# GpSimd multiplies the first layer's probabilities by their inverse sums; the first norm goes tile by tile

## The chip, the cores and the metric

One Trainium2 chip, eight cores. Each core computes two of the sixteen batch entries with the same program, and no core waits for another. The metric is the device time of the slowest core in microseconds (us). The names of the engines are those of the profile: PE is TensorE (matmuls), PEld its weight loads, DVE is VectorE, ACT is ScalarE, POOL is GpSimd, SP is SyncE, which only issues DMAs here.

## The reference, cut to what matters

```
x  = L0_attn_x                                   # 16 x 512 x 128
xn = layernorm(x)
# layer 0: 16 heads, causal, softmax
q, k, v = einsum(xn, Q), einsum(xn, K), einsum(xn, V)          # 64 wide, per head
att = where(causal, q @ k.T / 64, -inf)
p   = softmax(att)                               # exp(att - max) / sum
z   = sum over heads of W @ (p @ v)
x   = x + z + ffn(xn)                            # int8-like weights times 1/127, silu gate, 384 hidden
# layer 1
xn = layernorm(x)
x  = x + rotary_attention(xn) + top2_of_8_experts(xn)
```

The division `exp / sum` of layer 0 is the operation that moves in this case, and `xn = layernorm(x)` of the first batch entry is the one that is cut into tiles.

## The kernel before, in words

A batch entry has 512 rows, which are NB = 4 tiles of 128 rows on the partitions. Layer 0 runs over 16 units `u` (two batch entries times eight pairs of heads). A unit has two heads, j = 0 and 1; the head's number is g = 2u + j, from 0 to 31. For each head the scores are four causal blocks: row block i (128 rows) has (i + 1) x 128 columns, so a head's probabilities are 128 x 128, 128 x 256, 128 x 384 and 128 x 512, 1280 columns in all. Float products are made of three f16 products of a high and a low half, so each weight and each activation is split: a copy to f16 (`hi`) and the rest (`lo`).

The course of a head in layer 0, with the lines of the profile:

- PE projects queries and keys (L693 in unit 0, L700 later); ACT and DVE split them into halves (L825, L833 and L909, L914); SP moves the halves by DMA into the layout of the scores (L985, L986, not in unit 0).
- PE makes the scores (L736, and L738 adds the causal mask). DVE takes each row's negated maximum (L923), ACT the exponential with the row's sum (L842).
- DVE inverts the sums (L929) and multiplies the four blocks by them in place (L933); this is `Attention0.normalise`, which ends by raising `prob_ready`.
- PE waits for `prob_ready`, then transposes the ten 128 x 128 blocks (L754, `turn`). ACT copies them out (L853); PE weighs the values (L766); ACT and DVE split the result (L861, L938); PE projects it (L779); DVE adds it to x (L946).

Every engine runs its own list in the order in which the code writes it; only semaphores tie them. `vector_units`, `scalar_units` and `tensor_units` write the lists of layer 0. On DVE a unit reads: maxima of head j = 0, low halves of the next unit, (add), normalise head 0, maxima of head 1, low halves, (low half of y), normalise head 1. PE turns head (u, 0) late in unit u, behind the scores of head (u, 1) and the values of unit u - 1, and head (u, 1) in unit u + 1, behind the scores of (u + 1, 0) and the output projection of unit u - 1. `beside` is the class that fits the gated network of layer 0 and the start of layer 1 into gaps of these lists.

GpSimd has no part in a head. It splits weights (`Weights.split`, L480 and L482, and `split_pieces`, L391 and L393), does part of the gated network (L1270 to L1276), normalises the second batch entry's rows (L578), and rotates the queries of layer 1 (L1862 to L1885). Each piece of that work waits for a count of `prob_ready` that a table or an argument gives, so it starts when DVE has ended the multiplication of a given head:

```python
    BEFORE_SPLIT = {"w0": 1, "w": 2, "qk2": 3, "qk3": 4, "ffn": 6}
    BEFORE_PIECE = (12, 14, 16, 17, 18, 19, 20, 21, 23, 24, 25, 26)
```

The program starts with warm-up matmuls on PE, `WARM_UP = (56, 24)`: 56 ahead of the transposes of the first normalised rows and 24 behind them (L168). SP loads x of the first batch entry in one DMA (L405), waits for it, and then issues the other loads. DVE takes the statistics of all four tiles, computes 1/sqrt in 15 dependent steps (`Norm.step`), multiplies the four tiles (L578), PE transposes them into one bank (L585), ACT copies the high half (L590) and DVE the low half (L595), 512 columns each; then the first projections (L693) may start.

## Time and profile before

| | us |
|---|---|
| median of 3 runs (394.53 to 395.72) | 394.88 |
| the profiled execution | 394.68 |
| its span on the slowest core (core 0; all cores 390.7 to 392.5) | 392.5 |
| PE busy, share of the span | 364.9, 93% |
| DVE busy | 296.6, 76% |
| ACT busy | 278.7, 71% |
| POOL busy | 144.2, 37% |

Layer 0 fills the span from the start to about 191 us, layer 1 the rest. All times in this document are counted from the start of the span. The chain of waits is the list of instructions, followed back from the last one, each of which released the next; the timeline lists an engine's instructions in order of time, with the idle time ahead of each in brackets. A busy PE is not PE at its peak, since matmuls overlap: the distance between two starts says more than a duration.

### The profile page before, as it was taken

What the parts mean: (1) busy time and instruction counts of PE and PEld (TensorE: products, weight loads), DVE (VectorE), ACT (ScalarE), POOL (GpSimd) and SP (SyncE); (2) the same over time, 40 slices, a digit from 0 to 9 for tenths busy, and PEclk for the clock granted to TensorE, in tenths of its full rate; (3) what the DMA queues carried; (4) which work ended last, traced back from release to release, by engine and by line L of the source; (5) the groups of instructions that cost most, each with busy time, mean ns of one, the idle gap of its engine ahead of it and who ended that gap; (6) DMA issues with size and microseconds to landing.
All of it is one profiled execution on the core that took longest, in us unless ns stands there. A gap on an engine that the chain in (4) does not pass through costs nothing.

```text
span 392.5 us, 8456 instructions; the slowest of 8 cores (390.7 to 392.5 us)
## 1 busy us (share of the span) xinstructions
PE 364.9 (93%) x2978; PEld 212.4 (54%) x2978; DVE 296.6 (76%) x735; ACT 278.7 (71%) x637; POOL 144.2 (37%) x185
## 2 busy tenths in 40 slices
PE   5889999999999999999978797999999999999995
PEld 5546666676667667766635242333333326666663
DVE  3488898778887988887599979997677515565656
ACT  1359798999887889888746665767676765656562
POOL 5513443155331373453280656010000004565651
PEclk9699999999999999999999999999999999999999
DMA  5615555645444253331000000000000000001000
GB/s 132 196 43 121 126 135 129 134 114 126 109 106 108 52 117 81 67 82 42 2 0 2 0 2 2 1 0 2 0 3 0 2 0 2 3 0 29 2 2 27
DMA packets 15209, 20.57 MB, mean 52 GB/s; under 512 B 2752, under 2 KB 9152, under 8 KB 15168
## 3 DMA queue, kind: packets, MB, share of 16 engines
q1 hardware_dynamic: 15024, 19.78, 21.2%
q8 instruction: 24, 0.39, 0.5%
q10 hardware_dynamic: 144, 0.26, 0.4%
q14 instruction: 17, 0.14, 0.2%
HBM read 7.71 MB, written 0.52 MB: 21 GB/s over the span
## 4 chain that ended last, share of the span: by engine, by line
PE 69%; DVE 19%; ACT 4%; DMA 3%; issue 2%; SPq 2%; DVEq 0%; ACTq 0%
PE psum L1018 12%; PE psum L754 7%; DVE at_neg_max L1759 7%; PE psum L736 7%; PE psum L766 6%; PE psum L1571 6%; PE psum L1545 6%; PE psum L1029 5%; PE psum L1558 4%; PE psum L700 3%; PE psum L714 2%; PE psum L779 2%; DVE at_neg_max L923 2%; DVE at_prob L933 2%; ACT at_prob L842 2%
## 5 line engine op out<-in xcount | busy, mean ns | idle before, releaser
L1759 DVE TENSOR_REDUCE at_neg_max<-psum 128x1 f32<-128x512 f32 x128 | 83.4, 684 | 15.7 <-PE psum L1545 15.6
L1710 ACT ACTIVATE at_probT<-psum 128x1024 f32<-128x1024 f32 x64 | 62.6, 1022 | 28.4 <-PE psum L1558 28.0
L842 ACT ACTIVATE at_prob<-psum,at_neg_max 128x512 f32<-128x512 f32 (+3 forms) x128 | 65.8, 527 | 18.2 <-DVE at_neg_max L923 18.1
L923 DVE TENSOR_REDUCE at_neg_max<-psum 128x1 f32<-128x512 f32 (+3 forms) x128 | 53.8, 481 | 6.0 <-PE psum L738 5.8
L1545 PE MATMUL psum<-keys,qT 128*128 128x512 f16 x128 | 46.8, 384 | 8.4 <-DVE at_neg_max L1759 7.3
L1085 POOL TENSOR_TENSOR hidden_lo<-product,hidden_hi 128x512 f16<-128x512 f32 x33 | 37.6, 1160 | 39.4 <-ACT hidden_hi L1074 39.2
L736 PE MATMUL psum<-at_key,at_query 128*128 128x128 f16 (+7 forms) x256 | 46.1, 299 | 1.0 <-DMA at_key<-at_halves 0.7
L853 ACT ACTIVATE at_probT<-psum 128x512 f32<-128x512 f32 (+3 forms) x128 | 45.9, 464 | 0.2
L754 PE MATMUL psum<-ident,at_prob 128*128 128x128 f32 x320 | 41.4, 276 | 1.0 <-DVE at_prob L933 0.8
L933 DVE TENSOR_SCALAR at_prob<-at_prob,at_inv_total 128x128 f32<-128x128 f32 (+3 forms) x128 | 41.4, 386 | 1.1
L1558 PE MATMUL psum<-at_qmT,keys 128*128 128x512 f16 x128 | 37.8, 380 | 2.1 <-ACT at_qmT L1677 1.1
L766 PE MATMUL psum<-at_probT,at_val 128*64 128x512 f32 (+3 forms) x256 | 38.0, 439 | 0.5 <-ACT at_probT L853 0.4
L1545 PEld LDWEIGHTS psum<-keys,qT 128*128 128x128 f16 x128 | 11.5, 96 | 48.6 <-DVE at_neg_max L1759 43.9
L754 PEld LDWEIGHTS psum<-ident,at_prob 128*128 128x128 f32 x320 | 34.4, 141 | 4.1 <-issue 2.8
L1092 DVE TENSOR_TENSOR product<-act_gate,psum 128x512 f32<-128x512 f32 x35 | 24.0, 686 | 13.4 <-PE psum L1018 8.5
L1571 PE MATMUL psum<-at_probT,val 128*32 128x512 f32 x256 | 33.5, 603 | 0.0
L1055 ACT ACTIVATE act_gate<-psum 128x512 f32<-128x512 f32 x32 | 19.1, 597 | 18.8 <-PE psum L1018 18.6
L766 PEld LDWEIGHTS psum<-at_probT,at_val 128*64 128x64 f32 x256 | 17.0, 136 | 21.3 <-issue 16.9
L738 PE MATMUL psum<-causal,identb 128*128 128x128 bf16 x128 | 26.6, 220 | 0.0
L736 PEld LDWEIGHTS psum<-at_key,at_query 128*128 128x128 f16 (+1 forms) x256 | 20.1, 98 | 12.0 <-issue 1.1
L842 ACT ACTIVATION_READ_ACCUMULATOR at_prob<-psum,at_neg_max 128x1 f32 x128 | 26.1, 204 | 0.0
L1114 DVE SCALAR_TENSOR_TENSOR x<-psum,dense_w,x 128x128 f32<-128x128 f32 x64 | 18.0, 343 | 8.6 <-PE psum L1029 8.4
(240 smaller groups left out, 791.7 us busy)
## 6 DMA issues: line engine op xcount, KB each, us to landing
at_key<-at_halves SPq DMA_DIRECT2D x60, 128.0 KB, 2.4
at_query<-at_halves SPq DMA_DIRECT2D x60, 64.0 KB, 2.0
loaded_moe<-in_moe SPq DMA_DIRECT2D x4, 512.0 KB, 4.6
loaded_moe_down<-in_moe_down SPq DMA_DIRECT2D x2, 512.0 KB, 4.5
keys<-in_keys SPq DMA_DIRECT2D x4, 256.0 KB, 3.3
loaded_qk<-in_qk SPq DMA_DIRECT2D x3, 256.0 KB, 10.1
x<-in_L_attn_x SPq DMA_DIRECT2D x2, 256.0 KB, 7.1
loaded_v<-in_v SPq DMA_DIRECT2D x1, 512.0 KB, 3.5
```

What stands on the lines that cost most here:

```text
L736: pe.matmul(self.place[i], query[:, i * P:(i + 1) * P], key[:, 0:(i + 1) * P], start=n == 0, stop=False)
L754: mm = pe.transpose(bank[:, at + (i - kb) * P:at + (i - kb + 1) * P], self.prob[j][i][:, kb * P:(kb + 1) * P], self.c.ident[:, :])
L766: mm = pe.matmul(self.mix_bank[j * DQ:(j + 1) * DQ, kb * P:SEQ], self.val[:, kb, j * DQ:(j + 1) * DQ], self.probT[j][kb][:, :], start=kb = ...
L842: op = act.activation(self.prob[j][i][:, :], self.place[i], ACT.Exp, bias=self.neg_max[j][:, i:i + 1], accum_out=self.total[j][:, i:i + 1])
L923: op = dve.tensor_reduce(self.neg_max[j][:, i:i + 1], self.place[i], AX_X, ALU.max, negate=True)
L933: op = dve.tensor_scalar(prob, prob, self.inv_total[j][:, i:i + 1], None, ALU.mult)
L1018: mm = pe.matmul(bank, self.weights[w][:, e, m, k * P:(k + 1) * P], x[a], start=n == 0, stop=n == 2)
L1545: pe.matmul(self.max_bank[n % 2], self.qT[:, g, t * P:(t + 1) * P], self.c.keys[:, s, 0, :], start=True, stop=True).then_inc(self.max_scor ...
L1558: mm = pe.matmul(self.s_bank[half][:, n * SEQ:(n + 1) * SEQ], self.c.keys[:, s, 1, key * P:(key + 1) * P], self.qmT[group % 2][:, :], star ...
L1571: mm = pe.matmul(self.y_bank[s * STRIP:(s + 1) * STRIP, :], self.val[:, key, g * GH + s, :], self.probT[group % 2][:, s, key, :], start=ke ...
L1710: act.activation(self.probT[group % 2][:, s, 2 * half:2 * half + 2, :].rearrange("p k t -> p (k t)"), self.s_bank[half], ACT.Exp, scale=RO ...
L1759: dve.tensor_reduce(self.neg_max[group % 2][:, t, s:s + 1], self.max_bank[n % 2], AX_X, ALU.max, negate=True).then_inc(self.max_done, 1)
```

## The change

What it does:

- `Attention0.normalise` goes from DVE to GpSimd. DVE keeps the reciprocal (`invert`); GpSimd waits for `sums_inverted` and multiplies the four blocks, each by a column of `inv_total` (one value per partition) and by 1.0.
- GpSimd's list in layer 0 becomes a loop over the 32 heads: normalise head g, then `gpsimd_behind(g)`, a table of the work that it did before. The waits for counts of `prob_ready` (`BEFORE_SPLIT`, `BEFORE_PIECE`, `between`) are gone; what a piece starts behind is now its place in the list.
- x of the first batch entry comes in four DMAs, one per tile, each with its own semaphore; the statistics wait tile by tile, PE's transposes too (`first_turn`, into two banks), and the split of the transposed rows goes by two halves of 256 columns (`first_high`, `first_low`).
- The first guess of 1/sqrt takes one instruction instead of two (`ROOT = 4 + 1`), in all three norms that use it.
- `WARM_UP` is (88, 14).

The engines' lists, at the places the prediction speaks of. First GpSimd at the start of layer 0, behind the split of the value weights; `at_prob_0` to `at_prob_3` are the four blocks of a head, `W` the output weights, `QK` the query and key weights. Before:

```order
L480 TENSOR_SCALAR QK_hi<-loaded_qk 128x512 [waits w_qk1_loaded]
L482 TENSOR_TENSOR QK_lo<-loaded_qk,QK_hi 128x512 [waits w_pool_hi]
L480 TENSOR_SCALAR W_hi<-loaded_w 128x512 [waits at0_prob_ready,w_w_loaded]
L482 TENSOR_TENSOR W_lo<-loaded_w,W_hi 128x512 [waits w_pool_hi]
L480 TENSOR_SCALAR W_hi<-loaded_w 128x512 [waits at0_prob_ready,w_w_loaded]
L482 TENSOR_TENSOR W_lo<-loaded_w,W_hi 128x512 [waits w_pool_hi]
```

The same place now (heads 0 and 1):

```order
L545 TENSOR_SCALAR QK_hi<-loaded_qk 128x512 [waits w_qk1_loaded]
L550 TENSOR_TENSOR QK_lo<-loaded_qk,QK_hi 128x512 [waits w_pool_hi]
L1038 TENSOR_SCALAR at_prob_0<-at_prob_0,at_inv_total 128x128 [waits at0_sums_inverted]
L1038 TENSOR_SCALAR at_prob_1<-at_prob_1,at_inv_total 128x256
L1038 TENSOR_SCALAR at_prob_2<-at_prob_2,at_inv_total 128x384
L1038 TENSOR_SCALAR at_prob_3<-at_prob_3,at_inv_total 128x512
L545 TENSOR_SCALAR W_hi<-loaded_w 128x512 [waits w_w_loaded]
L550 TENSOR_TENSOR W_lo<-loaded_w,W_hi 128x512 [waits w_pool_hi]
L545 TENSOR_SCALAR W_hi<-loaded_w 128x512 [waits w_w_loaded]
L1038 TENSOR_SCALAR at_prob_0<-at_prob_0,at_inv_total 128x128 [waits at0_sums_inverted]
```

The four multiplications of a head stand ahead of each piece, and three pieces of weight work lie between head 0 and head 1.

GpSimd in the middle of layer 0, where the gated network runs beside the heads (`act_gate` is the gate's curve, `hidden` its product's halves, `moe` the experts' weights). Before:

```order
L1270 TENSOR_SCALAR act_gate<-act_gate 128x512 [waits beside_gate_taken]
L1272 TENSOR_TENSOR act_gate<-act_gate 128x512 [waits beside_curve_raised]
L1274 TENSOR_SCALAR hidden_0_hi<-product 128x512 [waits beside_product_ready]
L1276 TENSOR_TENSOR hidden_0_lo<-product,hidden_0_hi 128x512 [waits beside_hi_done]
L391 TENSOR_SCALAR moe_hi<-loaded_moe 128x512 [waits at0_prob_ready,w_moe0_loaded]
L393 TENSOR_TENSOR moe_lo<-loaded_moe,moe_hi 128x512 [waits w_piece_hi]
```

Now, from head 10's last block on to head 11:

```order
L1038 TENSOR_SCALAR at_prob_3<-at_prob_3,at_inv_total 128x512
L1372 TENSOR_SCALAR act_gate<-act_gate 128x512 [waits beside_gate_taken]
L1374 TENSOR_TENSOR act_gate<-act_gate 128x512 [waits beside_curve_raised]
L454 TENSOR_SCALAR moe_hi<-loaded_moe 128x512 [waits w_moe1_loaded]
L1038 TENSOR_SCALAR at_prob_0<-at_prob_0,at_inv_total 128x128 [waits at0_sums_inverted]
L1038 TENSOR_SCALAR at_prob_1<-at_prob_1,at_inv_total 128x256
L1038 TENSOR_SCALAR at_prob_2<-at_prob_2,at_inv_total 128x384
L1038 TENSOR_SCALAR at_prob_3<-at_prob_3,at_inv_total 128x512
L1379 TENSOR_SCALAR hidden_0_hi<-product 128x512 [waits beside_product_ready]
L1381 TENSOR_TENSOR hidden_0_lo<-product,hidden_0_hi 128x512 [waits beside_hi_done]
L459 TENSOR_TENSOR moe_lo<-loaded_moe,moe_hi 128x512 [waits w_piece_made]
```

The gate's curve now stands behind head 10's multiplication, and the product's halves behind head 11's.

DVE in unit 0, behind the second batch entry's statistics (`norm_`). Before:

```order
L539 TENSOR_SCALAR norm_t<-norm_t 128x4
L929 RECIPROCAL at_inv_total<-at_total 128x4 [waits at0_exp_done]
L933 TENSOR_SCALAR at_prob_0<-at_prob_0,at_inv_total 128x128 [waits at0_sums_inverted]
L933 TENSOR_SCALAR at_prob_1<-at_prob_1,at_inv_total 128x256
L933 TENSOR_SCALAR at_prob_2<-at_prob_2,at_inv_total 128x384
L933 TENSOR_SCALAR at_prob_3<-at_prob_3,at_inv_total 128x512
L923 TENSOR_REDUCE at_neg_max<-psum 128x1 [waits at0_s_ready] x2
```

Now:

```order
L611 TENSOR_TENSOR norm_means<-norm_stats 128x4 [waits norm0_chain]
L612 TENSOR_TENSOR norm_t<-norm_stats 128x4
L617 TENSOR_SCALAR norm_t<-norm_t 128x4
L1031 RECIPROCAL at_inv_total<-at_total 128x4 [waits at0_exp_done]
L1025 TENSOR_REDUCE at_neg_max<-psum 128x1 [waits at0_s_ready] x2
```

The next head's maxima follow the reciprocal at once.

The diff, cut to its core:

```diff
-WARM_UP = (56, 24)
+WARM_UP = (88, 14)
...
             warm_up(nc, c, pe, WARM_UP[0])
-            norm0.turn(pe, 0).then_inc(norm0.turned, 1)
+            norm0.first_turn(pe)
             warm_up(nc, c, pe, WARM_UP[1])
...
             pool.wait_ge(norm0.lo_done, 1)
-            w.split(pool, 0, w.FFN)
-            pool.wait_ge(at0.prob_ready, 5)
-            norm0.normalise(pool, 1)
-            w.split(pool, w.FFN, len(w.rest))
-            beside.gpsimd(pool)
-            w.split_pieces(pool, 2, 8)
-            c.norm1.newton(pool, 0)
-            c.norm1.normalise(pool, 0)
-            w.split_pieces(pool, 8, 12)
-            at1.gpsimd_first(pool)
+            w.split(pool, 0, 2)
+            for g in range(2 * UNITS):
+                at0.normalise(pool, g)
+                gpsimd_behind(pool, c, g)
...
+def gpsimd_behind(pool, c, g):
+
+    w, norm0, norm1, beside, at1 = c.weights, c.norm0, c.norm1, c.beside, c.attention1
+    if g == 0:
+        w.split(pool, 2, 3)
+        w.high(pool, 3)
+    elif g == 1:
+        w.low(pool, 3)
+        w.high(pool, 4)
...
+    elif g == 8:
+        w.split_piece(pool, 0)
+        w.piece_high(pool, 1)
+    elif g == 9:
+        w.piece_low(pool, 1)
+        w.split_piece(pool, 2)
+    elif g in (10, 12, 14):
+        k = (g - 10) // 2
+        beside.raise_gate(pool, k)
+        w.piece_high(pool, 3 + k)
+    elif g in (11, 13, 15):
+        k = (g - 11) // 2
+        beside.split_hidden(pool, k)
+        w.piece_low(pool, 3 + k)
...
+    elif g == 21:
+        norm1.newton(pool, 0)
+    elif g == 22:
+        norm1.normalise(pool, 0, range(0, 3))
+    elif g == 23:
+        norm1.normalise(pool, 0, range(3, NB))
+    elif g == 26:
+        w.wait_constants(pool)
+        pool.wait_ge(at1.cleared, 2)
+        pool.wait_ge(beside.queries_taken, 1)
+        at1.turn_parts(pool, 0, H, at1.rotating, 0)
...
-        sp.dma_start(c.x[:, 0:NB, :], x[:, 0:NB, :]).then_inc(self.x_loaded[0], 16)
-        sp.wait_ge(self.x_loaded[0], 16)
+        for t in range(NB):
+            sp.dma_start(c.x[:, t, :], x[:, t, :]).then_inc(self.x_landed[t], 16)
+        for t in range(NB):
+            sp.wait_ge(self.x_landed[t], 16)
         sp.dma_start(self.v[:, :], dram["v"]).then_inc(loaded["v"], 16)
...
         elif step == 4:
-            dve.tensor_scalar(t0.bitcast(I32), var.bitcast(I32), 1, None, ALU.logical_shift_right
+            dve.tensor_scalar(rstd.bitcast(I32), var.bitcast(I32), -0.5, ROOT_BITS, ALU.mult, ALU.add
                               ).then_inc(chain, 1)
-        elif step == 5:
-            dve.tensor_scalar(rstd.bitcast(I32), t0.bitcast(I32), -1, ROOT_BITS, ALU.mult, ALU.add
-                              ).then_inc(chain, 1)
...
+    def first_turn(self, pe):
         for t in range(NB):
+            n, at = divmod(t, NB // 2)
+            pe.wait_ge(self.normed_ready, t + 1)
+            mm = pe.transpose(self.half_bank[n][:, at * P:(at + 1) * P], self.normed[0][:, t, :], self.c.ident[:, :])
+            if t == NB // 2 - 1:
+                mm.then_inc(self.first_turned, 1)
+        mm.then_inc(self.turned, 1)
...
-    def normalise(self, dve, unit, j):
+    def invert(self, dve, unit, j):
         g = 2 * unit.number + j
         dve.wait_ge(self.exp_done, 3 * (g + 1))
         dve.reciprocal(self.inv_total[j][:, :], self.total[j][:, :]).then_inc(self.sums_inverted, 1)
-        dve.wait_ge(self.sums_inverted, g + 1)
+
+    def normalise(self, pool, g):
+        j = g % 2
+        pool.wait_ge(self.sums_inverted, g + 1)
         for i in range(NB):
             prob = self.prob[j][i][:, :]
-            op = dve.tensor_scalar(prob, prob, self.inv_total[j][:, i:i + 1], None, ALU.mult)
+            op = pool.tensor_scalar(prob, prob, self.inv_total[j][:, i:i + 1], 1.0, ALU.mult, ALU.mult)
         op.then_inc(self.prob_ready, 1)
```

The rows of the table that are left out hold, each, one to three of the same kinds of pieces: for heads 2 to 7 the other weights of layer 0, the second batch entry's norm (three tiles behind head 4, one behind head 5) and the router's; for heads 16 to 19 the experts' last six pieces; for heads 27 to 30 the rest of the rotation and the copies of the strips. Behind heads 20, 24, 25 and 31 stands nothing.

## Rows read from the trace of the kernel before

**Rows 1.** Busy time by stretch of layer 0 (us, then busy us and instructions per engine).

```profile
20.00:187.00 167.00, 162.55 (x1453) 111.40 (x1451) 140.76 (x382) 144.21 (x446) 66.21 (x83) 1.00 0.43 99
50.00:127.00 77.00, 76.86 (x703) 53.53 (x702) 64.72 (x165) 68.31 (x208) 28.31 (x34) 1.00 0.51 120
137.00:187.00 50.00, 48.98 (x460) 34.74 (x459) 41.46 (x108) 43.97 (x139) 24.09 (x33) 1.00 0.35 78
```

**Rows 2.** Chain of waits, units 7 to 11: start us, us, what.

```profile
96.75 1.10 PE psum L754 x10
...
106.63 0.67 PE psum L779 x12
...
116.56 0.67 PE psum L779 x12
...
120.28 2.01 PE psum L1197 x36
...
138.99 0.67 PE psum L779 x12
```

**Rows 3.** Chain of waits, the start.

```profile
5.84 0.88 DVE norm_stats L528 x4
9.81 1.12 DVE norm_normed L578 x4
...
14.65 2.64 PE psum L693 x6
17.94 0.69 DVE at_key L909
```

**Rows 4.** The first 20 us by 1 us; the eighth column from the left is PE's granted clock.

```profile
7.00:8.00 1.00, 0.73 (x14) 0.55 (x10) 0.86 (x7) 0.00 (x0) 0.00 (x0) 1.00 0.73 184
...
10.00:11.00 1.00, 0.02 (x1) 0.03 (x1) 1.00 (x5) 0.00 (x0) 0.00 (x0) 0.63 0.63 82
...
17.00:18.00 1.00, 1.00 (x6) 0.46 (x5) 0.47 (x2) 0.63 (x2) 0.92 (x2) 0.96 0.39 151
```

**Rows 5.** Chain of waits, units 0 to 2.

```profile
25.11 1.27 DVE at_prob L933 x4
...
35.91 4.90 DMA at_key<-at_halves
...
40.86 0.60 PE psum L736 x2
```

**Rows 6.** Timeline of PE in units 0 and 1, with its idle time.

```profile
26.44 1.31 PE L754 MATMUL psum<-ident,at_prob 128*128 128x128 f32 x10 [0.83 <-DVE at_prob L933]
28.72 0.38 PE L700 MATMUL psum<-xT_hi,QK_hi 128*128 128x512 f16 x1 [0.97 <-DVE at_halves L914]
...
31.35 1.26 PE L754 MATMUL psum<-ident,at_prob 128*128 128x128 f32 x10
```

**Rows 7.** Two heads of unit 6: DVE's and PE's timeline.

```profile
87.28 1.27 DVE L933 TENSOR_SCALAR at_prob<-at_prob,at_inv_total 128x128 f32<-128x128 f32 x4
90.67 0.67 DVE L1250 TENSOR_TENSOR product<-act_gate,psum 128x512 f32<-128x512 f32 x1
91.50 1.31 PE L754 MATMUL psum<-ident,at_prob 128*128 128x128 f32 x10
92.24 0.69 DVE L938 TENSOR_TENSOR at_yT_lo<-psum,at_yT_hi 128x512 f16<-128x512 f32 x1 [0.90 <-ACT at_yT_hi L861]
93.05 1.30 DVE L933 TENSOR_SCALAR at_prob<-at_prob,at_inv_total 128x128 f32<-128x128 f32 x4
```

**Rows 8.** Groups by shape: GpSimd's cheap operations; mean ns stands behind the busy us.

```profile
L1270 POOL TENSOR_SCALAR act_gate<-act_gate 128x512 f32<-128x512 f32 x3 | 1.9, 618 | 11.5 <-ACT act_gate L1230 11.5
L480 POOL TENSOR_SCALAR wqv_hi<-loaded_wqv 128x256 f16<-128x256 f32 x1 | 0.4, 404 | 0.0
L393 POOL TENSOR_TENSOR moe_lo<-loaded_moe,moe_hi 128x512 f16<-128x512 f32 x8 | 9.3, 1159 | 0.7
```

**Rows 9.** GpSimd's normalised tiles by line: ns min/median/max, first and last start.

```profile
L578 POOL TENSOR_SCALAR norm_normed<-x,norm_means,norm_rstd x12: 791/796/1136, 46.4 to 224.3; 128x128 f32<-128x128 f32 x12
```

More of the change, by code:

```diff
@@ L237, in _ @@
             w.high_half(act)
[L238 removed]
+            norm0.first_high(act)
             at0.scalar_first(act)
@@ L571, in newton, with normalise @@
             done += 4
-    def normalise(self, eng, b):
+    def normalise(self, eng, b, tiles=range(NB)):
         c = self.c
@@ L1848, in rotate, with of_heads, turn_parts @@
     def rotate(self, eng, lo, hi, rotating, n, done):
[L1850 to L1851 removed]
+        self.turn_parts(eng, lo, hi, rotating, n)
+        self.add_parts(eng, lo, hi, rotating, n)
+        self.take_rest(eng, lo, hi, rotating, n, done)
+    def of_heads(self, lo, hi):
+        return [t[:, :, lo:hi, :] for t in (self.q, self.rotated, self.crossed, self.packed)]
+    def turn_parts(self, eng, lo, hi, rotating, n):
+        c, half = self.c, DH // 2
+        q, rotated, crossed, _ = self.of_heads(lo, hi)
         def table(k, first, last):
```

214 lines of the change are left out of this document (130 added, 84 removed).

## Prediction

> **What bounds the kernel now.** I read the busy time by stretch first, then the chain of waits, then DVE's and PE's timelines where the chain leaves PE, and last the groups by shape for prices. The reader is to see three things.
>
> Most of layer 0 hangs on PE. From 50 to 127 us PE is busy 76.86 of 77 us, DVE 64.72, GpSimd 28.31 [rows 1]. The output projection L779 comes once a unit, at 106.63 and at 116.56 [rows 2]: 9.93 us a unit, or 4.97 us a head, when PE does nothing beside. Taking work from DVE in such a stretch gives nothing. Where the chain does go over DVE, between 116.56 and 138.99, two units took 22.43 us against 2 x 9.93 + 2.01 (the down projection, L1197) = 21.87 [rows 2], so only 0.6 us is lost there. From 137 to 187 PE is idle 1.0 us [rows 1].
>
> The start does not hang on PE's work. The statistics start at 5.84, the normalised tiles at 9.81, the first projections at 14.65, and DVE's second low half at 17.94 [rows 3]. PE's granted clock fell to 0.63 from 10 to 11 us after an idle stretch (the 56 warm-ups end 0.73 us into the row of 7 us) and was back at 0.96 only from 17 to 18 us [rows 4]; between them the projections run at half clock (1.2 GHz).
>
> In units 0 to 2 the chain goes over DVE's multiplication of head 0 (25.11, 1.27 us), then over a DMA of keys that is issued at 35.91 and takes 4.90 us, to the scores at 40.86 [rows 5].
>
> **The sum.** It is made against the profiled execution: 394.68 us, of which 392.5 is the span and 2.2 lies around it. The median of the runs is 394.88, 0.2 more.
>
> *The start.* Statistics by tile: when the last tile lands one statistic is left of four, 0.88 x 3/4 = 0.6 us saved [rows 3]. One step less in the root: 15 steps take 9.81 - 6.72 = 3.1 us, 0.2 each. From the first normalised tile to the first projection it is 4.84 us now [rows 3]. Then it is DVE's own list: four tiles 1.12, the low half of the weights 0.65, two low halves of 256 columns, 0.4 each (the 512 columns of the row at 17.94 take 0.69), 2.6 with the hand-overs; PE's transposes and ACT's copies run beside it, tile by tile. Saved 2.2. The 88 warm-ups: at the 14 in 0.73 us of the row of 7 us the 32 more end near 9.4, where the first tile is ready, so PE does not pause as it did. If the clock then holds at 2.4 GHz, the three-matmul groups run in half the time and the way from the first projection to the second low half is about 2.1 instead of 3.29: 1.2 saved. Together 4.2. Against it SP issues four DMAs for one, so the last tile may land later. No row shows a quarter of this load: I bound it by 0.5 earlier and 0.8 later and take 0.2. **Start: -4.0 us**, from -2.2 (tile late, clock not held) to -4.7.
>
> *The price N of one head on GpSimd.* This decides the rest, and no row shows GpSimd with one pointer scalar. With immediates it takes 618 ns for 512 columns and 404 ns for 256 [rows 8], so 0.84 ns a column and 0.19 us fixed: four blocks with 1280 columns make 1.8 us. With two pointer scalars and a subtraction it takes 796 ns for 128 columns [rows 9], 0.5 us more than the 0.3 that the immediates would make. If that 0.5 is fixed and half of it belongs to each pointer, N = 1.8 + 4 x 0.25 = 2.8. If all of it comes with the first, N = 3.8. If it is a cost per column, N = 0.8 + 1280 x 4.7 ns = 6.8. So N lies between 1.8 and 6.8. I take 2.3, between the immediate form and the halved pointer, since the new form has one pointer and ends in a multiplication by an immediate as the cheap rows do.
>
> DVE's four blocks take 1.27 us [rows 5] and GpSimd's would take 1.8 in the immediate form [rows 8], a ratio of 1.4.
>
> The Trainium skill, GPSIMD Engine Reference, section 8 (Key points), speaks against the move: "For elementwise work, the DVE is structurally ~2× faster." By that rule N would be 2 x 1.27 = 2.5 us and the gain below about 1 us smaller. Section 4.1 (Engine selection) of the same page calls operations with one input "roughly line-rate", which is rival B below.
>
> *Units 0 to 2.* Two paths lead to the scores of unit 2 at 40.86. One goes from DVE's low halves over SP's moves to the key DMA [rows 5]; the halves stand behind the next head's maxima, which start 1.27 us sooner without the multiplication. The other is PE's list. Its transposes at 26.44 wait for N instead of 1.3 us, and behind them PE stood 0.97 us for those low halves [rows 6]; as these come 1.27 sooner too, N up to 2.3 costs head 0 nothing. Head 1 comes later: GpSimd does three pieces of weights between the two heads, 0.62 + 1.16 + 0.62 [rows 8] and hand-overs, 2.5 us, so head 1 is done N + 2.5 + N behind head 0's inverse. That is 7.1 us; PE takes head 1 at 31.35, 6.2 us behind 25.11 [rows 5, 6], so its transposes move about 0.8 us back. Of the 1.27 us, 0.4 is left where the two paths meet: **-0.4 us** (1.0 gained at N = 1.8; 0.6 lost at 2.8, when head 1 is 1.8 us late). The six small loads that SP issues ahead of the key moves stay where they are.
>
> *The middle.* 1.27 us a head leaves DVE, which is not the bound; of the 1.6 us that PE loses between 116 and 187 us I give back 0.6. GpSimd must now hold the pace. What stands behind a head is at most 3.0 us where its pieces are of 512 columns (heads 9, 11 and their like: a low half 1.16 and a pair 1.16 + 0.62 [rows 8]), so N + 3.0 = 5.3 against the 4.97 of a head, or a little more where PE has work beside. A head may be late: PE transposes an even head 91.50 - 87.28 = 4.2 us after its sums are inverted [rows 7] and an odd one 96.75 - 93.05 = 3.7 us [rows 2, 7], and N is 2.3. So 1.4 us of lateness are covered. The gate's curve waits for N too (about 91.2 for a product that DVE does at 90.67 today), but DVE then idles 0.90 us until 92.24 [rows 7], which covers it. I take 0.3 us for lateness in units 8 and 10. The net is **-0.3 us**. Losing this cover costs 12 x (N - 2.7) us over heads 8 to 19: there stand twelve experts' pairs of 1.83 us and three gates of about 3.7, 33 us, and 12 N beside them, and the six units last 6 x 9.93 + 2.01 and some 3.5 for the gated network's other products, 65 us.
>
> *The end of layer 0.* The last head's exponentials come 1.27 us sooner, since its maxima stood behind DVE's multiplication; its own multiplication takes N - 1.3 longer. **-0.3 us** at N = 2.3.
>
> Layer 1 gets the same work. GpSimd's other pieces keep their order and end in time: strips and rotation stand behind heads 26 to 30 as they stood behind waits for the same heads. The sum: -4.0 - 0.4 - 0.3 - 0.3 = -5.0, so 389.7 for such an execution and **389.9** as a median.
>
> **The rivals.**
>
> *A. GpSimd becomes the bound (slower).* From 20 to 187 us GpSimd is busy 66.2 us now [rows 1]. With 32 N it needs 167 at N = 3.1, and the stretch of heads 8 to 19 overflows at 2.7; from N = 3.0 on its loss is larger than the start's gain. At N = 3.8 heads 8 to 19 lose 13 us, heads 0 to 7 about 8 and the rest 3: 394.9 - 5 + 24 = 414. At 6.8 it needs 284 us for 167: about 505. The rows of the norm speak for it, since 796 ns is 2.6 times the immediate form. Against it: all twelve of those tiles are the two-pointer form, and every GpSimd row with immediates, add or multiply, lies on one line.
>
> *B. N = 1.8, pointers are free.* Then units 0 to 2 give 1.0, the middle 0.6, the end 0.8: 394.9 - 4.0 - 2.4 = 388.5, and 387.6 with the start at its best.
>
> *C. N = 2.8, latencies eat into the start.* Units 0 to 2 lose 0.6, the stretch of heads 8 to 19 about 1.2, products that wait about 0.6, and the end gains 0.2 less than nothing: 394.9 - 4.0 + 2.6 - 0.6 = 392.9.
>
> *D. The start does not give what it should.* x in four DMAs lands 0.8 late and the clock is not held: -2.2, and with N near 2.8 nothing is left: 394.9. For it: the load of x is the first thing on the chain, and SP's issues come one after the other. Against it: the bytes are the same.
>
> **How the numbers follow.** Forecast (N 2.0 to 2.6, 388.6 to 391.4): 0.31. B 0.22. C 0.20. D 0.08. A 0.19, of which 0.05 at N between 3.0 and 3.3 (395 to 400) and the rest far above. Faster by over 0.3%, about what a measurement of this kernel can tell from no change, is below 393.7: forecast, B and nearly all of C, 0.72. D is the same, 0.08; with A, slower is 0.20. The range 387.0 to 399.0 holds all but the far part of A and thin edges, about 0.82.
>
> **What would show it.** Right: the second low half of DVE near 13.9 instead of 17.94; PE's granted clock at 1.00 through the first projections; GpSimd's four blocks in 1.8 to 2.6 us from first start to last end; L779 still 9.9 us apart in units 8 and 9; PE's transposes L754 with no idle time ahead of them that GpSimd ended. Wrong: transposes that wait for GpSimd through the whole of layer 0 (A); a last tile of x that lands after 6.5 us, or a clock of 0.5 between 10 and 17 us (D); scores of unit 2 that start after 37 us (C). A GpSimd duration that differs where DVE is busy would show a cost that I did not put in.

## The result and the profile after

The changed kernel takes 390.29 us (median of four runs, 389.54 to 391.45) where the kernel before takes 395.15 beside it: a ratio of 0.988, 95% interval 0.985 to 0.991, so 4.9 us less. The forecast was 389.9. Run again in another group it took 390.56 (390.38 to 390.9) against 394.97: 0.989. Five executions among the experiments, in which cores of one die show a lower mean granted clock (0.81 to 0.98), took 420 to 447 us; no median below counts them.

Of the page of the changed kernel, the busy times (us, share of the span, instructions):

```profile
PE 363.5 (94%) x3000; PEld 213.6 (55%) x3000; DVE 257.8 (66%) x604; ACT 280.4 (72%) x638; POOL 207.9 (54%) x313
```

DVE lost 39 us of busy time, GpSimd (POOL) got 64, PE does the same work. The start on the slowest core (core 0), by DVE's timeline (start, us, engine, line, operation, out<-in; in brackets the idle time before it and what ended it), in the first 15 us; `...` marks lines left out here and below:

```profile
5.52 0.29 DVE L606 BATCH_NORM_STATS2 norm_stats<-x 128x6 f32<-128x128 f32 x1 [5.52 <-DMA x<-in_L_attn_x]
6.52 0.72 DVE L606 BATCH_NORM_STATS2 norm_stats<-x 128x6 f32<-128x128 f32 x3 [0.71 <-DMA x<-in_L_attn_x]
...
10.15 1.11 DVE L653 TENSOR_SCALAR norm_normed<-x,norm_means,norm_rstd 128x128 f32<-128x128 f32 x4
...
14.73 0.68 DVE L1011 SCALAR_TENSOR_TENSOR at_key<-psum,at_key 64x512 f16<-64x512 f32 x1
```

PE's timeline of the same core, at the places that the prediction named:

```profile
12.59 0.40 PE L795 MATMUL psum<-xT_hi,QK_hi 128*64 128x512 f16 x1 [0.15 <-DVE xT_lo L681]
...
24.08 2.40 PE L856 MATMUL psum<-ident,at_prob 128*128 128x128 f32 x10 [1.68 <-POOL at_prob L1038]
26.27 0.63 PE L802 MATMUL psum<-xT_hi,QK_hi 128*128 128x512 f16 x1
...
37.88 0.59 PE L838 MATMUL psum<-at_key,at_query 128*128 128x512 f16 x2
...
102.91 0.22 PE L881 MATMUL psum<-W_hi,at_yT_hi 128*128 128x128 f16 x1
...
112.81 0.22 PE L881 MATMUL psum<-W_hi,at_yT_hi 128*128 128x128 f16 x1
...
185.25 1.31 PE L856 MATMUL psum<-ident,at_prob 128*128 128x128 f32 x10 [0.87 <-POOL at_prob L1038]
```

The second low half comes at 14.73 instead of 17.94 [rows 3]; the scores of unit 2 at 37.88 instead of 40.86 [rows 5]; the output projection (now L881) at 102.91 instead of 106.47 and, 9.90 us on, at 112.81 instead of 116.40 (first starts on the timelines of both; the chain of [rows 2] takes it up 0.16 us later). On this core PE waits for GpSimd twice in all of layer 0, 1.68 us for the first head and 0.87 for the last. The first wait has a companion, in the windows (us; busy shares with instruction counts of PE, PEld, DVE, ACT, POOL; granted TensorE clock; DMA share; GB/s):

```profile
10.00:11.00 1.00, 0.45 (x2) 0.28 (x2) 0.96 (x5) 0.00 (x0) 0.00 (x0) 1.00 0.94 289
...
13.00:14.00 1.00, 1.00 (x6) 0.53 (x5) 0.00 (x0) 0.54 (x1) 0.92 (x2) 1.00 1.10 253
...
25.00:26.00 1.00, 1.00 (x6) 1.00 (x6) 0.00 (x0) 0.60 (x1) 1.00 (x2) 0.50 0.50 109
```

A window of the first projections in the kernel before, on its core 0:

```profile
15.00:16.00 1.00, 1.00 (x4) 0.49 (x3) 0.00 (x0) 0.00 (x0) 1.00 (x1) 0.50 0.89 347
```

In this execution of the changed kernel the clock is held through the first projections, where it was 0.50 before, but it falls in unit 0 behind the 1.68 us of idle PE: the ten transposes take 2.40 us there and 1.31 elsewhere. Not on every core. The spans by core, with the mean clock:

```profile
core 0: 387.7 us, clock 0.993
core 1: 385.4 us, clock 0.998
core 2: 385.4 us, clock 1.000
core 3: 387.3 us, clock 0.993
core 4: 386.8 us, clock 0.993
core 5: 387.2 us, clock 0.993
core 6: 385.8 us, clock 0.997
core 7: 387.1 us, clock 0.995
```

Cores 0, 3, 4, 5 and 7 show a clock of 0.5 for some three us between 22 and 28 us and end at 387.2 on average; cores 1, 2 and 6 do not and end at 385.5. The same windows of the kernel before show the drop in unit 0 on six cores, though not on core 0, whose rows the prediction read; that kernel's PE stands 0.83 and 0.97 us there. The metric is the slowest of eight.

GpSimd's four blocks of the first head, first on its timeline and then grouped by shape (busy us, mean ns, idle before):

```profile
21.98 2.05 POOL L1038 TENSOR_SCALAR at_prob<-at_prob,at_inv_total 128x128 f32<-128x128 f32 x4 [4.27 <-DVE at_inv_total L1031]
```

```profile
L1038 POOL TENSOR_SCALAR at_prob<-at_prob,at_inv_total 128x512 f32<-128x512 f32 x1 | 0.7, 692 | 0.0
...
L1038 POOL TENSOR_SCALAR at_prob<-at_prob,at_inv_total 128x128 f32<-128x128 f32 x1 | 0.4, 366 | 4.3 <-DVE at_inv_total L1031 4.3
```

From first start to last end a head is 2.05 us, so N = 2.05.

### The profile page after: what moved, and what is told of

It reads as the page before. It is cut to its first block, busy times and chain, and to the rows that moved or that the text cites. A ratio compares the mean times of both kernels' runs of the same rounds, so it can differ in the third digit from the quotient of the medians.

```text
span 387.7 us, 8481 instructions; the slowest of 8 cores (385.4 to 387.7 us)
## 1 busy us (share of the span) xinstructions
PE 363.5 (94%) x3000; PEld 213.6 (55%) x3000; DVE 257.8 (66%) x604; ACT 280.4 (72%) x638; POOL 207.9 (54%) x313
## 4 chain that ended last, share of the span: by engine, by line
PE 78%; DVE 14%; ACT 3%; issue 2%; DMA 1%; POOL 1%; SPq 0%; DVEq 0%; ACTq 0%
PE psum L1123 12%; PE psum L868 10%; PE psum L856 9%; PE psum L838 9%; DVE at_neg_max L1862 7%; PE psum L1674 6%; PE psum L1648 6%; PE psum L1134 5%; PE psum L802 5%; PE psum L1661 4%; PE psum L816 3%; PE psum L881 3%; PE psum L840 2%; DMA x<-in_L_attn_x 1%; PE psum L1616 1%
## 5 line engine op out<-in xcount | busy, mean ns | idle before, releaser
L1038 POOL TENSOR_SCALAR at_prob<-at_prob,at_inv_total 128x128 f32<-128x128 f32 (+3 forms) x128 | 65.7, 531 | 35.2 <-DVE at_inv_total L1031 35.1
L856 PE MATMUL psum<-ident,at_prob 128*128 128x128 f32 x320 | 42.3, 280 | 2.6 <-POOL at_prob L1038 2.6
L856 PEld LDWEIGHTS psum<-ident,at_prob 128*128 128x128 f32 x320 | 35.3, 143 | 5.4 <-POOL at_prob L1038 2.9
L1648 PEld LDWEIGHTS psum<-keys,qT 128*128 128x128 f16 x128 | 11.5, 96 | 48.5 <-DVE at_neg_max L1862 43.7
L944 ACT ACTIVATION_READ_ACCUMULATOR at_prob<-psum,at_neg_max 128x1 f32 x128 | 30.0, 234 | 0.0
L1877 POOL CAST packed_max<-at_neg_max 128x8 f16<-128x8 f32 x8 | 1.8, 220 | 48.1 <-DVE at_neg_max L1862 48.1
```

The lines of the kernel that those rows point to most:

```text
L856: mm = pe.transpose(bank[:, at + (i - kb) * P:at + (i - kb + 1) * P], self.prob[j][i][:, kb * P:(kb + 1) * P], self.c.ident[:, :])
L944: op = act.activation(self.prob[j][i][:, :], self.place[i], ACT.Exp, bias=self.neg_max[j][:, i:i + 1], accum_out=self.total[j][:, i:i + 1])
L1038: op = pool.tensor_scalar(prob, prob, self.inv_total[j][:, i:i + 1], 1.0, ALU.mult, ALU.mult)
L1648: pe.matmul(self.max_bank[n % 2], self.qT[:, g, t * P:(t + 1) * P], self.c.keys[:, s, 0, :], start=True, stop=True).then_inc(self.max_scor ...
```

## The experiments

### Which half of the change brings the time

The start alone (the multiplication back on DVE):

```diff
+        dve.wait_ge(self.sums_inverted, g + 1)          # invert()
+        for i in range(NB):
+            op = dve.tensor_scalar(prob, prob, self.inv_total[j][:, i:i + 1], None, ALU.mult)
+        op.then_inc(self.vector_prob, 1)
-        pool.wait_ge(self.sums_inverted, g + 1)         # normalise()
+        pool.wait_ge(self.vector_prob, g + 1)
+        return
```

> The changed kernel with the multiplication given back to DVE; GpSimd waits for each head and keeps its new order. Theory (the start and the move add up, the move is worth the 1.3 to 1.5 us that the out projections gained between units 8 and 14, less what GpSimd's longer first head costs): out projections 9.9 us apart, 3.3 us earlier than before from unit 2 on and no more than that later; no idle stretch of 1.7 us and no drop of the granted clock in unit 0, so perhaps 0.4 more there; 391.5 us (390.9 to 392.2). Rival 1 (the start brings everything, the move nothing): as the changed kernel or below, 389.5 to 390.3. Rival 2 (the early start is lost again in the key moves of units 1 and 2 while DVE still multiplies): scores of unit 2 above 39.5 us, 393 or more.

Measured: 390.69 us against 394.89, 0.990 (0.988 to 0.991): 4.2 us for the start alone. By medians the move is worth 0.1 to 0.4 us on top of it, between the theory's range and rival 1; by the out projections it is worth more: the last one of layer 0 starts at 198.53 us on the slowest core here, at 197.46 in the changed kernel (197.3 and 196.4 as the mean of eight cores). And unit 0's clock did fall (cores 0, 2, 4, 5, 6 and 7), which the theory had excluded. On PE's timeline this row has a wait that is gone in the changed kernel:

```profile
133.54 0.23 PE L819 MATMUL psum<-VT_hi,xT_hi 128*128 128x128 f16 x1 [0.45 <-DVE at_yT_lo L1060]
```

It is DVE's low half of y, standing behind the multiplication: the out projections on either side are 10.53 us apart here and 9.90 with the move. What the move brings in the middle are such waits. "The start alone" is not only the start, though: GpSimd keeps its new order here, and the later norms their shorter root. From the third out projection to the last but two it takes 117.1 us here, 117.7 in the kernel before and 116.1 in the changed one, so about 0.6 of the 4.2 us lies in the middle. Which of the two brings it was not run by itself.

The move alone:

```diff
-WARM_UP = (88, 14)
+WARM_UP = (56, 24)
-            norm0.first_turn(pe)
+            norm0.turn(pe, 0).then_inc(norm0.turned, 1)
```

with `first_high`, `first_low` and the four loads put back likewise.

> The changed kernel with the first norm as before (x in one DMA, one transposed bank of 512 columns, 56 and 24 warm-ups); the root with one step less stays. Theory (terms add): the middle gives its 1.3 to 1.5 us, units 0 to 2 about nothing, since the transposes of head 0 wait 0.8 longer and the clock drops with them: 393.7 us (393.0 to 394.4). Rival 1 (the move is worth nothing by itself): 394.9 to 395.4. Rival 2 (the move alone loses, its latency being covered only behind the early start): above 395.5.

Measured: 393.2 us, 0.996 (0.995 to 0.998), so about 1.6 us: the theory's range, and head 0 waits 1.68 us there as the theory has it. 4.2 and 1.6 make 5.8 where both together bring 4.4 to 4.9. The 0.6 us of the new order and the shorter root are in both halves (the same stretch of out projections takes 116.25 us here), so they are counted twice.

### What the clock of unit 0 costs, and what the move is worth without it

> The changed kernel unaltered, as the base for the three others of this call: 390.3 us (389.8 to 390.9). Theory (the drop of the clock in unit 0 falls on some cores by chance, and a core that has it ends 1.6 us later): again 3 to 6 of the 8 cores show a granted clock of 0.5 between 22 and 28 us, and they are the slower ones by 1.2 to 2. Rival (the drop is set by the program): the same five cores.

Measured: 390.56. The drop is on cores 0, 1, 2, 5, 6 and 7 this time; cores 3 and 4, without it, end at 385.0 and 385.9. So it is not tied to a core; within one group, too, core 2 has a mean clock of 1.000 in one execution and 0.993 in the next. On this program, with the same 1.7 us of idle PE everywhere, it falls on some cores and not on others. Core 1, the slowest with 388.7 us and a mean of 0.991, has it for some six us instead of three. In the untraced execution of 391.45 us seven of the eight cores show 0.994 or less and the slowest, at 389.6, shows 0.989, so a longer or a second drop is likely there.

Twenty-four warm-up matmuls in that idle stretch:

```diff
+            for _ in range(24 if u == 0 else 0):
+                pe.matmul(self.pT_bank[2][:, 0:P], self.c.identb[:, :], self.c.identb[:, :], start=True, stop=True)
             for k in range(len(self.TURNS)):
                 self.turn(pe, unit, 0, k)
```

> The changed kernel with 24 more warm-up matmuls on PE in unit 0 between the scores of head 1 and the transposes of head 0, where PE waits 1.7 us for GpSimd's first head. Theory (PE's idle stretch lets the granted clock fall, and the half clock behind it costs the slowest cores 1.6 us): no core below 0.9 between 20 and 30 us, transposes of head 0 in 1.3 us on all cores, and the slowest core 1.2 to 1.6 us faster, 388.9. Rival 1 (the wait itself is the price; behind it PE waits for low halves and moved keys anyway): under 0.4 us faster. Rival 2 (24 matmuls run past GpSimd's end and delay the transposes): up to 0.5 slower.

Measured: 388.99 us, 0.985 (0.983 to 0.986), 1.6 below the unaltered kernel of the same group. PE on its slowest core:

```profile
21.94 1.50 PE L907 MATMUL psum<-identb 128*128 128x128 bf16 x24
23.79 1.31 PE L856 MATMUL psum<-ident,at_prob 128*128 128x128 f32 x10 [0.35 <-POOL at_prob L1040]
...
28.26 1.31 PE L856 MATMUL psum<-ident,at_prob 128*128 128x128 f32 x10 [0.53 <-POOL at_prob L1040]
```

In this execution (387.84 us) no core is under 0.99 from 5 to 380 us, and the spans lie between 385.0 and 386.0. The theory holds for unit 0. The median is that of less lucky executions: in three of the five, one or two cores end at 387.1 to 387.7 with a mean clock of 0.996, as the core of the next experiment does that loses it between 11 and 15 us; no trace of these was kept. The two executions without such a core take 387.8. The transposes take 1.31 us again, and a wait shows that the cores with the drop did not have: 0.53 us for head 1, which comes late because three pieces stand between the two heads.

> The changed kernel with unit 0's value projection (twelve matmuls, 0.7 us) moved ahead of the transposes of head 0, and 12 warm-up matmuls behind it. Theory: as with the 24 warm-ups the clock holds, and 0.7 us of work leaves the list behind the wait: 1.6 to 2.2 us faster than the changed kernel, 388.4. Rival (behind it PE waits for DVE's low halves, 31.05 us, and for moved keys, so useful work earlier brings no more than the clock): as the 24 warm-ups within 0.3 us.

```diff
+            if u == 0:
+                self.project_values(pe, unit)
+                for _ in range(12):
+                    pe.matmul(self.pT_bank[2][:, 0:P], self.c.identb[:, :], self.c.identb[:, :], start=True, stop=True)
...
-            self.project_values(pe, unit)
+            if u > 0:
+                self.project_values(pe, unit)
```

Measured: 389.07 us, 0.984 (0.983 to 0.986). The rival: useful work brings no more than the warm-ups, since the wait for head 1 grows to 1.20 us. One core lost its clock between 11 and 15 us and was the slowest, 387.2; the other seven end at 386.0 or before, as with the 24 warm-ups.

The start alone, with such fills:

```diff
+            for _ in range(14 if u == 0 else 0):
+                pe.matmul(self.pT_bank[2][:, 0:P], self.c.identb[:, :], self.c.identb[:, :], start=True, stop=True)
             for k in range(len(self.TURNS)):
                 self.turn(pe, unit, 0, k)
+            if u == 0:
+                self.project_values(pe, unit)
```

> The multiplication back on DVE (the start alone), with 14 warm-up matmuls ahead of unit 0's transposes and unit 0's value projection between them and the next projection, where PE waits 0.8 and 1.0 us. Tells what the move is worth when the clock of unit 0 falls on no core; to be set beside the changed kernel with 24 warm-ups, 388.99. Theory (the out projections gain 1.1 us by the move in units 0 to 14, the rest of the difference being chance of the clock): no core under 0.9 between 20 and 30 us, 390.0 (389.6 to 390.5). Rival (the move is worth only what the medians of the two unfilled kernels differ by, 0.1 to 0.4): 389.1 to 389.4.

Measured: 390.49 us, 0.989 (0.987 to 0.990). No core drops in unit 0, but three did between 11 and 15 us (388.3 to 388.7), so the median does not decide. The other five end at 386.6 on average against 385.5 for the eight cores of the changed kernel with 24 warm-ups: on cores that keep their clock the move is worth 1.1 us, as the out projections said (the two fills are not the same). In the plain kernels most of it is hidden, because a core that drops in unit 0 loses 1.7 us with the move and 1.0 to 1.2 without.

### The parts of the start

> The changed kernel with x of the first batch entry in one DMA again; the statistics wait for that one, everything else stays by tile. Theory (four DMAs land the last tile 0.7 us later, and the statistics by tile give back 0.15 of that): normalised tiles 0.5 us earlier, near 9.6 on the slowest core, and the whole 0.3 to 0.6 us faster than the changed kernel, 389.8. Rival 1 (the landing of the last tile varies from run to run and four DMAs are worth the predicted 0.4): 0.3 to 0.5 slower, 390.7. Rival 2 (the start is paid back by later waits): equal within 0.2.

```diff
-        for t in range(NB):
-            sp.dma_start(c.x[:, t, :], x[:, t, :]).then_inc(self.x_landed[t], 16)
-        for t in range(NB):
-            sp.wait_ge(self.x_landed[t], 16)
+        sp.dma_start(c.x[:, 0:NB, :], x[:, 0:NB, :]).then_inc(self.x_landed[0], 16)
+        sp.wait_ge(self.x_landed[0], 16)
```

Measured: 391.38 us, 0.991 (0.989 to 0.992), 0.8 slower than the four DMAs. My theory, drawn from core 0, had the sign wrong. DVE's timeline of its core 5, the load of x:

```profile
6.72 0.87 DVE L604 BATCH_NORM_STATS2 norm_stats<-x 128x6 f32<-128x128 f32 x4 [6.72 <-DMA x<-in_L_attn_x]
```

PE's timeline of that core, the transposes of the first rows:

```profile
10.90 1.10 PE L662 MATMUL psum<-ident,norm_normed 128*128 128x128 f32 x4 [2.08 <-DVE norm_normed L651]
```

And its window with the first projections:

```profile
14.00:15.00 1.00, 1.00 (x4) 0.50 (x3) 0.00 (x0) 0.36 (x1) 0.92 (x2) 0.50 0.86 294
```

One DMA lands between 5.24 and 6.72 us by core. With one DMA the means of the statistics start at 7.63 on the last core here, at 7.64 in the kernel before and 7.78 in the move alone; with four at 7.28 in the first run of the changed kernel, 7.03 in the second. Four DMAs help the core that is last, while core 0, whose rows I had, got its x earlier from one (means at 6.74 before, 7.28 after; 6.27 in the second run of four). And where x is late (cores 1, 5 and 7, spans 389.1 to 389.6) PE idles 1.7 to 2.1 us behind the 88 warm-ups and loses the clock; the other five end at 385.2 to 388.0. So much of the 0.8 us is the clock's.

> The changed kernel with the warm-ups of before, 56 and 24 instead of 88 and 14; all else by tile. Tells the clock's part of the start from the shorter way. Theory (the 88 warm-ups hold the clock, and what the half clock costs is the way from the first projection to the scores, 4.0 to 4.2 us on a core that lost it against 2.97): all or nearly all cores show a granted clock of 0.5 from some point between 9 and 14 us on, and the kernel is 0.9 to 1.4 us slower than the changed one, 391.5 to 391.9. Rival 1 (the shorter way alone is enough, the projections at half clock hide behind DVE's low halves): within 0.3, 390.3 to 390.8. Rival 2 (a core that spends the half clock at 12 us keeps its clock through unit 0, so the two drops replace one another): within 0.5, and few cores with a drop in unit 0.

```diff
-WARM_UP = (88, 14)
+WARM_UP = (56, 24)
```

Measured: 392.15 us, 0.993 (0.992 to 0.995), 1.6 to 1.9 slower than the changed kernel. Windows of its slowest core, 4:

```profile
11.00:12.00 1.00, 1.00 (x13) 1.00 (x11) 0.64 (x2) 0.18 (x1) 0.27 (x1) 0.50 0.66 120
26.00:27.00 1.00, 1.00 (x7) 1.00 (x6) 0.00 (x0) 0.60 (x1) 1.00 (x2) 0.50 0.45 98
```

Seven cores lose the clock between 9 and 12 us, and six of these lose it again in unit 0, five of them for more than six us instead of three; rival 2 falls. From the first normalised tile to the first projection it takes 3.9 to 4.1 us on the five slowest instead of 2.4: the clock's price lies there as much as in the projections, and my theory (0.9 to 1.4) counted the latter alone. The longer drops in unit 0 are in the 1.6 to 1.9 us too.

### How far GpSimd was from being the bound

```diff
         pool.wait_ge(self.sums_inverted, g + 1)
+        for k in range(1 if g < 26 else 0):
+            pool.wait_ge(self.c.scratch_ready, 1 * g + k + 1)
+            pool.tensor_scalar(self.c.target, self.c.scratch, 1.0, 1.0, ALU.mult, ALU.mult
+                               ).then_inc(self.c.scratch_ready, 1)
```

> The changed kernel with one more operation of GpSimd on a scratch tile (128x512 with immediates, 0.62 us) ahead of the multiplication of heads 0 to 25; its result is used by nothing. A head costs 2.05 + 0.7 = 2.75 us. By the prediction's rule (threshold at N = 2.7, units 0 to 2 lose 1 us against 2.05): rival C's case, about 2.5 us over the changed kernel, 392.5 to 393. Rival theory (GpSimd has slack everywhere but in unit 0, where PE's idle stretch grows from 1.7 to 2.4): 0.7 to 1.2 over it, 391.0 to 391.5, and no idle time of PE behind GpSimd between 40 and 180 us.

Measured: 394.92 us, 1.000 (0.999 to 1.001): the whole gain, the start's too, is gone at a head of 2.65 us (0.62 and 2.05, by GpSimd's timeline). The loss of 4.4 to 4.6 is larger than both expectations. PE on its slowest core:

```profile
25.54 2.35 PE L861 MATMUL psum<-ident,at_prob 128*128 128x128 f32 x10 [2.25 <-POOL at_prob L1047]
...
80.77 0.41 PE L861 MATMUL psum<-ident,at_prob 128*128 128x128 f32 x2 [0.67 <-DVE product L1364]
...
118.03 1.31 PE L861 MATMUL psum<-ident,at_prob 128*128 128x128 f32 x10 [0.34 <-POOL at_prob L1047]
```

The first out projection is 1.65 us later than in the changed kernel, the third 2.1 and the last 5.4 (the third 1.9 and the last 5.2 as means of eight cores). So some 3.3 us are lost behind 60 us, and not all of them carry GpSimd's name: the product that the last transposes of head 10 wait for is DVE's, and it waits for GpSimd's gate, which stands behind head 10 on GpSimd.

> The same with two such operations: a head costs 3.4 us. By the prediction's rule GpSimd is the bound in heads 8 to 19, 12 x (3.4 - 2.7) = 8.4 us, and heads 0 to 7 with up to 2.5 us of pieces behind each lose some 0.9 each from when their lateness is used up, 3 to 6 us: 401 to 405. Rival theory (lateness of 1.4 us a head and idle GpSimd between the pieces cover it): under 394. In between (396 to 400): only the stretch of heads 8 to 19 overflows and PE's waits for GpSimd lie between 80 and 150 us.

The edit is the same with `2` for `1`. Measured: 408.16 us, 1.034 (1.032 to 1.035). The waits of PE on its slowest core (us in total, times, longest):

```profile
PE psum L861 <- POOL at_prob L1047: 12.4, 15, 3.0
...
PE psum L861 <- DVE product L1364: 5.0, 3, 1.7
```

Rival A's state, and dearer than its rule: 17.6 to 17.9 us above the changed kernel where the rule made 11 to 15. From 2.65 to 3.36 us a head (3.36 by GpSimd's timeline of this core) every us of N costs about 19, from 2.05 to 2.65 about 7.5.

### What makes GpSimd's operation dear

```diff
+            for m in (P, SEQ):
+                a, b = c.scratch[:, 0:m], c.target[:, 0:m]
+                for x, y, f, g in ((1.0, 1.0, ALU.mult, ALU.mult), (p, 1.0, ALU.mult, ALU.mult),
+                                   (p, q, ALU.mult, ALU.mult), (1.0, 1.0, ALU.subtract, ALU.mult),
+                                   (p, 1.0, ALU.subtract, ALU.mult), (p, q, ALU.subtract, ALU.mult)):
+                    pool.tensor_scalar(b, a, x, y, f, g)
```

> The changed kernel with twelve more operations of GpSimd ahead of its first split, on a scratch tile that nothing uses: tensor_scalar on 128x128 and on 128x512, each with scalars (immediate, immediate), (pointer, immediate) and (pointer, pointer), as multiplication twice and as subtraction then multiplication. For prices only. Theory 1 (a pointer costs a fixed 74 ns, a second one more, and subtraction as much as multiplication): 128x128 at 0.30, 0.37, 0.45 us for both, 128x512 at 0.62, 0.69, 0.77. Theory 2 (it is the second pointer that costs): (pointer, pointer) 0.75 to 0.8 in either form at 128 columns, the others below 0.4. Theory 3 (it is the subtraction): 0.75 to 0.8 for all that subtract, immediate or not.

Its GpSimd groups by shape, in the order of the list; the mean in ns stands behind the comma. First the six of 128 columns, on core 0:

```profile
L315 POOL TENSOR_SCALAR rotated<-crossed 128x128 f32<-128x128 f32 x1 | 0.3, 301 | 0.1
L315 POOL TENSOR_SCALAR rotated<-crossed,ident 128x128 f32<-128x128 f32 x1 | 0.4, 372 | 0.1
L315 POOL TENSOR_SCALAR rotated<-crossed,ident 128x128 f32<-128x128 f32 x1 | 0.4, 448 | 0.1
L315 POOL TENSOR_SCALAR rotated<-crossed 128x128 f32<-128x128 f32 x1 | 0.6, 647 | 0.1
L315 POOL TENSOR_SCALAR rotated<-crossed,ident 128x128 f32<-128x128 f32 x1 | 0.7, 711 | 0.1
L315 POOL TENSOR_SCALAR rotated<-crossed,ident 128x128 f32<-128x128 f32 x1 | 0.8, 794 | 0.1
```

Then the first four of 512 columns, on core 1:

```profile
L315 POOL TENSOR_SCALAR rotated<-crossed 128x512 f32<-128x512 f32 x1 | 0.7, 716 | 0.1
L315 POOL TENSOR_SCALAR rotated<-crossed,ident 128x512 f32<-128x512 f32 x1 | 0.7, 686 | 0.1
L315 POOL TENSOR_SCALAR rotated<-crossed,ident 128x512 f32<-128x512 f32 x1 | 0.8, 767 | 0.1
L315 POOL TENSOR_SCALAR rotated<-crossed 128x512 f32<-128x512 f32 x1 | 1.9, 1922 | 0.1
```

Theory 3 comes nearest: a pointer costs about 75 ns, the subtraction doubles the operation at 128 columns and makes it 1.92 us at 512. (The 716 ns of the first line is no clean price: the same multiplication by immediates takes 610 to 618 ns all 26 times on core 0 of the run with one dummy a head.) Of the 0.5 us by which the norm's 796 ns [rows 9] exceed the immediate form, 0.35 are the subtraction's and 0.15 those of both pointers. (The kernel itself took 393.69 us in one run; on core 0 GpSimd's splits start at 19.79 us there and at 12.63 in the changed kernel.)

### A version that beats both

```diff
-WARM_UP = (88, 14)
+WARM_UP = (96, 14)
-            w.split(pool, 0, 2)
+            w.split(pool, 0, 3)
-        w.split(pool, 2, 3)
         w.high(pool, 3)
```

on top of the value projection and the 12 warm-ups ahead of unit 0's transposes.

> The changed kernel with unit 0's value projection and 12 warm-up matmuls ahead of its transposes, GpSimd's pair of pieces for the first half of the output weights ahead of head 0 instead of behind it (GpSimd idles 4.3 us there), and 96 first warm-ups instead of 88. Theory (head 1 comes 1.8 us sooner on GpSimd, and PE's wait of 0.5 to 1.2 us for it goes): 0.5 to 1.0 below the 389.0 of the two fills, 388.2. Rival 1 (DVE's low halves and the moved keys are next): 388.7 to 389.0. Rival 2 (the output weights land too late on some cores and hold head 0): above 389.3.

Measured: 387.14 us (387.02 to 387.18), 0.980 (0.979 to 0.982): 3.2 to 3.4 below the changed kernel and 1.9 below the medians of the fills, more than the theory's. Against the two executions of the 24 warm-ups that no early drop made longer (387.76 and 387.84) it is 0.7, within the theory. PE's timeline of its slowest core:

```profile
23.79 1.31 PE L855 MATMUL psum<-ident,at_prob 128*128 128x128 f32 x10 [0.34 <-POOL at_prob L1042]
...
26.90 1.26 PE L855 MATMUL psum<-ident,at_prob 128*128 128x128 f32 x10
```

GpSimd's of the same core, the moved piece and head 1:

```profile
17.39 0.61 POOL L544 TENSOR_SCALAR W_hi<-loaded_w 128x512 f16<-128x512 f32 x1
...
24.73 2.06 POOL L1042 TENSOR_SCALAR at_prob<-at_prob,at_inv_total 128x128 f32<-128x128 f32 x4 [0.40 <-DVE at_inv_total L1035]
```

Head 1 now waits for its sums and not for pieces, its transposes start at 26.90 with no idle time ahead, and no core lost the clock before the last microseconds; in the other three executions no core's mean is under 0.997. How much the 96 warm-ups and how much the moved pair bring was not separated.

## Why the prediction was right, point by point

The time was right to 0.4 us, the sign and, in kind, the mechanism too. That the number came so near is in part luck, since terms that were wrong cancelled. On core 0 of the two profiled executions the third out projection comes 3.3 us sooner (62.74 and 59.43) where start and units 0 to 2 were to bring 4.4; from there to the last but two another 1.6 are gained where the middle was to bring 0.3; the end loses 0.1 where 0.3 was to be gained. The three make 4.8, and the forecast's 5.0.

- **The start, -4.0.** 4.2 by itself, of which 0.6 lies in the middle. The way from the first normalised tile to the first projection (2.6 forecast) took 2.44, and to the second low half 2.14 (2.1 forecast). Two terms inside were mis-sized. The clock, 1.2, measured 1.6 to 1.9, with its longer drops in unit 0: I priced the projections and left out the transposes and warm-ups at half clock. The four DMAs, put at a loss of 0.2 for want of a row, measured a gain of 0.8, much of it through the clock; core 0's rows alone would have said a loss (5.84 before, 6.52 for the last three tiles after, just past my sign of rival D, with the clock held all the same). By difference 1.5 to 1.8 us are left for what I had put at 3.0 (statistics, root, tile by tile), the 0.6 included; that was not run by itself, and these terms overlap.
- **The price N, 2.3.** 2.05, inside 1.8 to 6.8 and near the end of the immediate form. The reason was wrong: I shared the 0.5 us of the norm's form between two pointers; they cost 75 ns each, and the rest is subtraction. Right by the row chosen as nearest, wrong in the cause. Against DVE's 1.27 us it is a factor of 1.6. The Trainium skill, GPSIMD Engine Reference, section 8 (Key points), says twice, and this trace lies below that.
- **Units 0 to 2, -0.4.** Right where the clock holds: from the second low half to the third out projection it takes 43.3 us on cores 1, 2 and 6 of the changed kernel and 43.7 on cores 1 and 3 of the start alone. Head 0 costs nothing there, as forecast: PE's 1.68 us ahead of the transposes replace the 0.83 ahead of them and the 0.97 behind them [rows 6], since the low halves have come by then. The lateness of head 1 is as forecast too (0.52 us of PE wait on these cores). What the sum lacked was the clock: it falls in unit 0 on six cores before and on five or six after, core 0 of before does not show it, and behind the one long wait it costs more (1.7 us against 1.0 to 1.2 in the start alone), so that the cores that drop gain nothing here (44.7 and 44.6 us for the same way). The scores of unit 2 at 37.88 us were my sign of rival C; they came so late from the clock, not from N, as core 1 shows, which keeps it:

```profile
35.68 0.59 PE L838 MATMUL psum<-at_key,at_query 128*128 128x512 f16 x2
```

- **The middle, -0.3.** About -1.6 by the out projections from the third one to the last but two (62.74 to 180.44 us on core 0 before, 59.43 to 175.55 after). Of these, 1.0 is the move (59.66 to 176.76 in the start alone) and 0.6 is there without it. I gave back 0.6 of 1.6 us that PE lost there and charged 0.3 for lateness; the waits for y's low half were mostly DVE's multiplication, and no wait for GpSimd came at N = 2.05.
- **The end, -0.3.** 0.1 lost instead: the last out projection but one comes 10.85 us behind the one before it, against 10.71 for the start alone, since PE waits 0.87 us for the last head. That its exponentials did not come sooner by what the multiplication takes longer is the likely reason, not shown by a run.
- **Rivals A and C.** The threshold holds in kind: N + 3.0 against 4.97 is the right comparison, and N = 2.05 just passes. But the 1.4 us of lateness cover less than I let them: the whole change breaks even at N = 2.65, not 3.0, because units 0 to 2 charge some 2 us and the gate's product charges through DVE. C's 392.9 at N = 2.8 was too cheap for the same reason: 394.9 was measured at 2.65.
- **Rival B.** Its best case adds up to 387.8 from 394.9, the base of its other figure; the 387.6 is made from the profiled execution's 394.68.

## What to carry over

Read the start on all cores: a load that is later on one core may be earlier on the one that sets the time. Where work moves to another engine, look at the first use, where its longer latency makes one long idle stretch of PE, and ask whether that stretch costs only itself or the clock as well; a few matmuls that nobody needs gave back 1.6 us here. And test a new bound by lengthening the operation: one dummy a head showed that 0.6 us more of N would have taken the whole gain, the start's included. At 7.5 us for one of N the move's own 1.1 us would go with some 0.15 of it, an estimate from these two runs.

## What was not expected of the hardware

- GpSimd's `tensor_scalar` with a subtraction: 647 ns at 128 columns and 1922 at 512, against 301 and 610 to 618 for two multiplications, all by immediates.
- GpSimd and DVE do hinder one another. In the price run on core 0 the two 512-column operations with pointers took 2.18 us where core 1 needed 1.55; core 0's fell on DVE's low half of the weights (core 7's, at the same times, took 2.18 too). GpSimd's timeline of core 0:

```profile
11.37 2.18 POOL L315 TENSOR_SCALAR rotated<-crossed,ident 128x512 f32<-128x512 f32 x2
```

And DVE's:

```profile
10.20 1.40 DVE L666 TENSOR_SCALAR norm_normed<-x,norm_means,norm_rstd 128x128 f32<-128x128 f32 x4
11.53 0.67 DVE L532 TENSOR_TENSOR QK_lo<-loaded_qk,QK_hi 128x512 f16<-128x512 f32 x1
```

  DVE's four tiles took 1.40 us there and 1.11 in the changed kernel with GpSimd idle. The Trainium skill, SBUF — State Buffer, section "SBUF: two separate sides", calls the pair of ports that the two share "an **exclusive lock**, not a bandwidth split"; this trace agrees, with 0.6 us on one side and 0.3 on the other. The multiplication of the probabilities shows none of it (at most 712 ns at 512 columns on any core).
- ACT's exponentials got longer with the move, 712 ns against 688 at 512 columns and 234 against 204 for reading the sums, 24 and 30 ns each; with the multiplication back on DVE they are 688 and 203. Why is open.
